# A third result buffer in the second node stage, and 21 of 28 chunks of x rows gathered ahead into a table

**Trace summary.** The page is one execution under the profiler, slowest core; times in us unless marked ns, Lnnn a source line. Parts: engine busy times, 40 slices in busy tenths (PEclk is TensorE's granted clock), DMA queues, the critical chain, the costliest instruction groups (busy, mean ns, idle before and its releaser), DMA issues. The chain is left out here.

```text
span 3544.6 us, 38519 instructions
## 1 busy us (share of the span) xinstructions
PE 1381.6 (39%) x4538; PEld 832.6 (23%) x4538; DVE 2667.6 (75%) x12392; ACT 1820.7 (51%) x7247; POOL 2358.3 (67%) x2420
## 2 busy tenths in 40 slices
PE   0011221002553554555530355577773343333331
PEld 0001010001222541222210122355552111333221
DVE  7886574614997986999978599578875886777775
ACT  0000221502882225888853488488884886555553
POOL 7775775677775537777751577377775775577776
PEclk9997555556777876777765677688886555655665
DMA  2222442223544653444422544355443444556552
GB/s 59 63 53 87 126 134 57 75 77 74 157 144 143 192 148 93 132 130 132 131 85 90 160 152 141 98 150 151 146 136 91 151 155 129 97 99 99 96 100 50
DMA packets 239683, 406.14 MB, mean 115 GB/s; under 512 B 54230, under 2 KB 162444, under 8 KB 238026
## 3 DMA queue, kind: packets, MB, share of 16 engines
q1 hardware_dynamic: 156498, 255.04, 21.1%
q0 software_dynamic: 78208, 140.93, 20.0%
q10 hardware_dynamic: 4856, 8.93, 0.8%
HBM read 230.49 MB, written 177.24 MB: 115 GB/s over the span
## 5 line engine op out<-in xcount | busy, mean ns | idle before, releaser
L1519 POOL DMA_INDIRECT big<-sums,s_dstart_i x392 | 374.8, 956 | 137.6 <-issue 131.5
L2353 POOL DMA_INDIRECT out_rows<-g_result,s_scatter x196 | 207.4, 1058 | 88.9 <-issue 57.7
L1464 POOL DMA_INDIRECT back<-record,edge_of x196 | 190.1, 970 | 90.4 <-issue 57.6
L2685 POOL DMA_INDIRECT v_y<-mixed,dst_gather x196 | 189.7, 968 | 90.5 <-issue 46.9
L2353 POOL DMA_INDIRECT out_rows<-v_result,d_scatter x196 | 196.7, 1004 | 75.2 <-issue 55.4
L910 POOL DMA_INDIRECT gd_ring<-in_x,dst_gather x196 | 185.9, 949 | 91.0 <-issue 57.6
L616 POOL DMA_INDIRECT big<-in_x,src_gather x196 | 190.3, 971 | 67.7 <-issue 61.2
L2396 POOL DMA_INDIRECT big<-mixed_m,src_gather x196 | 187.3, 956 | 67.0 <-issue 59.4
L1107 POOL DMA_INDIRECT big<-hidden,src_start_i x196 | 187.6, 957 | 63.6 <-issue 57.9
L1110 POOL DMA_INDIRECT aj<-hidden_aj,dst_start_i x196 | 187.9, 959 | 59.7 <-issue 58.5
L1648 PE MATMUL psum<-s_space,big 128*128 128x128 f32 x588 | 107.7, 355 | 235.7 <-DVE s_space L1641 157.2
(11 more groups left out here) (638 smaller groups left out, 6726.4 us busy)
## 6 DMA issues: line engine op xcount, KB each, us to landing
zc_x<-in_x SPq DMA_DIRECT2D x38, 625.0 KB
out_rows<-zc_result SPq DMA_DIRECT2D x38, 625.0 KB
zn_x<-in_x SPq DMA_DIRECT2D x36, 625.0 KB
out_rows<-zn_result SPq DMA_DIRECT2D x36, 625.0 KB
sums<-big SPq DMA_DIRECT2D x12, 1848.0 KB, 10.2
hidden<-h_hid SPq DMA_DIRECT2D x28, 462.0 KB
x_dst<-gd_ring SPq DMA_DIRECT2D x28, 448.0 KB
hr_keys<-sorted_keys SPq DMA_DIRECT2D x28, 448.0 KB
```

The lines of the kernel that those rows point to most:

```text
L1464: gp.indirect_dma_start(out=self.B["back"][:, t, :], out_offset=None, in_=self.B["record"], in_offset=bass.IndirectOffsetOnAxis(ap=self.B[ ...
L1519: gp.indirect_dma_start(out=big[:, t, :], out_offset=None, in_=B["sums"][layer], in_offset=bass.IndirectOffsetOnAxis(ap=B["s_dstart_i"][:, ...
L2353: gp.indirect_dma_start(out=B["out"], out_offset=bass.IndirectOffsetOnAxis(ap=B[name][:, t:t + 1], axis=0), in_=result[c % 2][:, g, :], in ...
L2685: gp.indirect_dma_start(out=ys[c % 2][:, g, :], out_offset=None, in_=B["mixed"], in_offset=bass.IndirectOffsetOnAxis(ap=B["dst_start_t"][: ...
```

**Timings so far.**

| what | value |
|---|---|
| time, median of 3 | 3547.96 us |
| the profiled execution's own time | 3546.3 us |
| its span | 3544.6 us |
| VectorE, GpSimd, ScalarE, TensorE busy | 75%, 67%, 51%, 39% of the span |
| x rows gathered for the table (L1492) | 98 transfers, 1059 ns each on GpSimd; 89.5 us idle before them, 46.2 of it until a store to the table had landed |
| result scatters of the second node stage (L2353) | 196 transfers, 1058 ns each; 88.9 us idle before them |
| x rows gathered in the second node stage (L2312) | 98 transfers, 1020 ns each; 77.4 us idle before them |

**Task.**

```python
def hconv(x, W, att, b, row, col):
    xw = x @ W
    logits = leaky_relu((xw @ a_i)[row] + (xw @ a_j)[col], 0.2)
    alpha = segment_softmax(logits, col, N)
    edge_feat = B_inv[:, None] * segment_sum(alpha[:, None] * xw[row], col, N)
    return D_inv[:, None] * segment_sum(alpha[:, None] * edge_feat[col], row, N) + b
...
out1 = prelu(hconv(x, W1, att1, b1, row, col), prelu_a)
out1 = prelu(hconv(out1, W2, att2, b2, row, col) + x, prelu_a)
x = layernorm(x + out1)
...
h = gelu(concatenate([x[src], edge_attr]) @ M1 + mb1)
agg = segment_sum(h @ M2 + mb2, dst, N)
y = (z - mean(z)) * rsqrt(var(z) + EPS) * gamma + beta     # z = x + agg
x = layernorm(x + y)
```

**Patch.**

`SourceRows` is given a list of chunks, now those whose number is no multiple of 4: 21 chunks in place of 14. It gathers them during the first node stage with the same ring of two. The second node stage loads these 21 from the table and gathers the remaining 7 itself. The result has three buffers there in place of two, the third in space that the sorted order of destinations no longer uses; so the loop bodies of VectorE and ScalarE are unrolled by 6 in place of 2 (`turns_of`), and VectorE waits for `z_free` of one chunk earlier. Two scratch areas change places for it.

```diff
+X_BESIDE_W1 = [c for c in range(C) if c % 4 != 0]
+X_BESIDE_SUMS = []
+X_LOADED = sorted(X_BESIDE_W1 + X_BESIDE_SUMS)
...
+def turns_of(size, eng, n, depth, body, tallies=()):
+
+
+    def live(c):
+        return [0 <= c - k < n for k in range(depth + 1)]
+    for c in range(size):
+        body(c, c // 2, c % size, live(c))
+    turns = (n - size) // size
+    with eng.Fori(0, turns, 1) as i:
+        for tally, each in tallies:
+            tally.loop(i, size * each)
+        for k in range(size):
+            body(i * size + (size + k), i * (size // 2) + (size // 2 + k // 2), k, [True] * (depth + 1))
+    for tally, each in tallies:
+        tally.end(turns, size * each)
+    for c in range(size + size * turns, n + depth):
+        body(c, c // 2, c % size, live(c))
...
-        x_src = dram("x_src", [EP // 2, D])
+        x_src = dram("x_src", [len(X_LOADED) * G * P, D])
...
     def gather(self, gp):
-        n = C // 2
-        table = self.B["x_src"].rearrange("(p c g) d -> p c g d", c=n, g=G)
+        n = len(self.chunks)
+        table = x_src_table(self.B)
...
-            gp.dma_start(table[:, k, :, :], self.ring[k % 2][:, :, :]).then_inc(self.kept[k % 2], 16)
-        for k in range(n):
+            gp.dma_start(table[:, X_LOADED.index(self.chunks[k]), :, :], self.ring[k % 2][:, :, :]).then_inc(self.kept[k % 2], 16)
+        for k, c in enumerate(self.chunks):
             wait(gp, self.kept[k % 2], 16 * (k // 2))
             for g in range(G):
-                t = (2 * k + 1) * G + g
+                t = c * G + g
...
-        sources, runs = SourceRows(nc, ctx, B), RunSums(nc, ctx, B, "hr", B["edge_w_space"][:, :].rearrange("p (g r) -> p g r", r=P))
+        sources, runs = SourceRows(nc, ctx, B, "xs", X_BESIDE_W1), RunSums(nc, ctx, B, "hr", B["edge_w_space"][:, :].rearrange("p (g r) -> p g r", r=P))
...
+        result = [sb(f"result{n}", [P, G, D]) for n in range(2)]
+        result.append(B["orders"]["d"]["space"][:, 0:G * D].rearrange("p (g d) -> p g d", d=D))
...
+                slot, ready, made = place % 2, result[place % 3], result[(place + 1) % 3]
...
-                    wait(dve, z_free, c - 3)
+                    wait(dve, z_free, c - 4)
...
-                        ins = vec.scalar_tensor_tensor(out=result[slot][:, g, :], in0=v[slot][:, g, :],
+                        ins = vec.scalar_tensor_tensor(out=made[:, g, :], in0=v[slot][:, g, :],
...
-            turns(dve, C + 1, 3, body, [(fin, 4)])
+            turns_of(6, dve, C + 1, 3, body, [(fin, 4)])
...
-                elif c % 2 == 0:
+                elif c in X_LOADED:
+                    gp.dma_start(xs[c % 2][:, :, :], table[:, X_LOADED.index(c), :, :]).then_inc(x_loaded[c % 2], 16)
+                else:
                     gather(c)
-                else:
-                    gp.dma_start(xs[1][:, :, :], table[:, c // 2, :, :]).then_inc(x_loaded, 16)
```

More of the change, by code:

```diff
@@ L1473, with __init__ @@
 class SourceRows:
[L1476 to L1479, removed]
+    def __init__(self, nc, ctx, B, name, chunks):
+        self.nc, self.B, self.chunks = nc, B, chunks
+        self.ring = [ctx.enter_context(nc.sbuf_tensor(f"{name}_ring{k}", [P, G, D], F32)) for k in range(2)]
+        self.inn, self.kept = ([semaphore(nc, ctx, f"{name}_{n}{k}") for k in range(2)] for n in ("in", "kept"))
     def gather(self, gp):
-        n = C // 2
-        table = self.B["x_src"].rearrange("(p c g) d -> p c g d", c=n, g=G)
+        n = len(self.chunks)
+        table = x_src_table(self.B)
         def keep(k):
             gp.wait_ge(self.inn[k % 2], 16 * G * (k // 2 + 1))
-            gp.dma_start(table[:, k, :, :], self.ring[k % 2][:, :, :]).then_inc(self.kept[k % 2], 16)
-        for k in range(n):
+            gp.dma_start(table[:, X_LOADED.index(self.chunks[k]), :, :], self.ring[k % 2][:, :, :]).then_inc(self.kept[k % 2], 16)
+        for k, c in enumerate(self.chunks):
             wait(gp, self.kept[k % 2], 16 * (k // 2))
             for g in range(G):
-                t = (2 * k + 1) * G + g
+                t = c * G + g
                 self.nc.gpsimd.indirect_dma_start(
@@ L1498, in gather, with x_src_table @@
         for k in range(2):
-            gp.wait_ge(self.kept[k], 16 * (n // 2))
+            gp.wait_ge(self.kept[k], 16 * len(range(k, n, 2)))
+def x_src_table(B):
+    return B["x_src"].rearrange("(p c g) d -> p c g d", c=len(X_LOADED), g=G)
 def conv_nodes(nc, B, layer):
@@ L2094, in second_rows @@
         y_stored, m_stored = [sem(f"y_stored{k}") for k in range(2)], sem("m_stored")
-        x_in, x_loaded = [sem(f"x_in{n}") for n in range(G)], sem("x_loaded")
+        x_in, x_loaded = [sem(f"x_in{n}") for n in range(G)], [sem(f"x_loaded{n}") for n in range(2)]
         attr_cleared, attr_in, edge_w_in = sem("attr_cleared"), sem("attr_in"), sem("edge_w_in")
         scattered = [sem(f"sc{n}") for n in range(G)]
-        runs = RunSums(nc, ctx, B, "gr", None, B["tmp_all"][0:TH, 0:FIXED * P].rearrange("p (a r) -> p a r", r=P))
+        runs = RunSums(nc, ctx, B, "gr", None, B["orders"]["d"]["space"][0:TH, G * D:G * D + FIXED * P].rearrange("p (a r) -> p a r", r=P))
         flipped, y_flipped, ms = (sb(n, [P, G * D]) for n in ("flipped", "y_flipped", "m"))
-        xs, v, ys, result = ([sb(f"{k}{n}", [P, G, D]) for n in range(2)] for k in ("x", "v", "y", "result"))
+        xs, v, ys = ([sb(f"{k}{n}", [P, G, D]) for n in range(2)] for k in ("x", "v", "y"))
+        result = [sb(f"result{n}", [P, G, D]) for n in range(2)]
+        result.append(B["orders"]["d"]["space"][:, 0:G * D].rearrange("p (g d) -> p g d", d=D))
         pre, factor = sb("pre", [P, G, D]), sb("factor", [P, G, D])
@@ L2105, in second_rows, with loaded, gathered @@
         dev, inv = sb("dev", [P, 2, G]), sb("inv", [P, 2, G])
-        dense = B["orders"]["d"]["space"][0:TH, 0:FIXED * P * 3].rearrange("p (a n) -> p a n", a=FIXED)
+        dense = B["tmp_all"][0:TH, 0:FIXED * P * 3].rearrange("p (a n) -> p a n", a=FIXED)
+        def loaded(c):
+            return sum(1 for k in X_LOADED if k <= c and k % 2 == c % 2)
+        def gathered(c):
+            return sum(1 for k in range(c + 1) if k not in X_LOADED)
         block = ctx.enter_context(nc.Block())
@@ L2116, in _, with body @@
             vec.memset(dense[96:TH, FIXED - 1, :], 0.0).then_inc(attr_cleared, 1)
-            def body(c, pair, slot, live):
+            def body(c, pair, place, live):
                 newest, second, third, oldest = live
+                slot, ready, made = place % 2, result[place % 3], result[(place + 1) % 3]
                 other = 1 - slot
@@ L2139, in body @@
                     for g in range(tiles(c - 3)):
-                        ins = vec.tensor_scalar(result[other][:, g, :], result[other][:, g, :], u_mean[:, g:g + 1],
+                        ins = vec.tensor_scalar(ready[:, g, :], ready[:, g, :], u_mean[:, g:g + 1],
                                                 u_inv[:, g:g + 1], ALU.add, ALU.mult)
@@ L2162, in body @@
                     fin.after(ins)
-                    vec.tensor_tensor(result[slot][:, 0:n, :], result[slot][:, 0:n, :], wide(rows_["beta"][:, :], n), ALU.add)
+                    vec.tensor_tensor(made[:, 0:n, :], made[:, 0:n, :], wide(rows_["beta"][:, :], n), ALU.add)
                     vec.tensor_scalar(u_mean[:, :], u_total[:, :], -1.0 / D, B["beta_mean"][:, 0:1], ALU.mult,
@@ L2193, in body @@
                     n = tiles(c)
-                    for arrived in (x_in[0:n], [x_loaded])[slot]:
-                        pe.wait_ge(arrived, pair * 16 + 16)
+                    if c in X_LOADED:
+                        pe.wait_ge(x_loaded[slot], 16 * loaded(c))
+                    else:
+                        for arrived in x_in[0:n]:
+                            pe.wait_ge(arrived, 16 * gathered(c))
                     wait(pe, added, c)
@@ L2220, in _, with body @@
             fin = Finished(act, act_own)
-            def body(c, pair, slot, live):
+            def body(c, pair, place, live):
                 newest, second, third, oldest = live
+                slot, made = place % 2, result[(place + 1) % 3]
                 if second:
@@ L2261, in body @@
                     act.wait_ge(u_up, c - 1)
-                    squares(nc, fin, result[slot], u_mean, [factor[:, g, :] for g in range(n)], u_sq)
+                    squares(nc, fin, made, u_mean, [factor[:, g, :] for g in range(n)], u_sq)
                     nc.scalar.activation(u_dev[:, :], u_sq[:, :], ACT.Sqrt, bias=B["eps"][:, 0:1], scale=1.0 / D)\
@@ L2267, in body @@
                     copy_flipped(ms, 6, m_up, n)
-            turns(act, C + 1, 3, body, [(fin, 2)])
+            turns_of(6, act, C + 1, 3, body, [(fin, 2)])
         @block.sync
@@ L2305, in _ @@
         def _(gp):
-            table = B["x_src"].rearrange("(p c g) d -> p c g d", c=C // 2, g=G)
+            table = x_src_table(B)
             def gather(c):
                 for g in range(G):
```

(12 more changed lines are left out.)

**After the run.** The kernel needs nearly the same time, 0.47% more.

The changed kernel takes 3563.99 us (median of 4 runs, 3561.12 to 3566.74) against 3548.22 us before (4 runs, 3546.59 to 3550.43): 15.8 us more, ratio 1.0047 with a 95% interval of 1.0035 to 1.0058. The profiled execution took 3561.12 us, its span is 3559.4 us.

The account below looks back on a forecast made before the run. The prediction took GpSimd to end the first node stage and a pace of about 14.1 us a chunk to set the second: 58 us more, 30 less, 3548 + 28 = 3576 us; it predicted 3577 us, range 3560 to 3595.

Parts of the forecast that it names:

- The main cause: First node stage: GpSimd, not VectorE, ends the stage, about 60 us later, taken as 58.
- the first term: First node stage: seven more chunks at 13.7 us each cost GpSimd 7 x 13.7 = 96 us.
- that lighter stretch: First node stage after VectorE's part is done: less contention, so 58 us is taken in place of about 60.
- The free time: First node stage: GpSimd, done by about 1291, stands idle until the fixed rows at 1327.13, so 36 us are free.
- The change gives back 30 us in the second stage: Second node stage: the pace falls from 15.3 to about 14.1 us a chunk, so 25 chunks give back 30 us.
- the slower of two averages: Second node stage: GpSimd needs 14.0 us a chunk on average, VectorE 13.8; the pace becomes about 14.1.
- The longer unrolled bodies cost nothing: VectorE and ScalarE: the longer unrolled loop body is taken for nothing, or a microsecond or two.
- The way to the other side: Second node stage: GpSimd held it through unbooked waits; pace some 12.6 us a chunk, 68 us less, 3538 us in all.

**Why the prediction was right.**

The main cause, as forecast: GpSimd's gathers for the table end the first node stage. The seven extra chunks kept GpSimd busy until 270 us into the stage, while VectorE's last instruction ended 222 us in, and the stage grew from 237.8 to 286.3 us. That is more than the 28.9 us that the second stage gives back. With only the 14 chunks gathered and the second stage left as changed, the kernel took 3520.5 us; with a third ring buffer for the gathered rows and nothing left out, 3521.0 us. The change took 3564.0 us; the kernel before took 3548.2 us timed beside the change and 3549.5 us timed beside the other two. Each of the two runs takes the loss away, and the second shows what it was made of: waits of 2.5 to 4.6 us until a store had left a ring of two, 61.5 us in 19 places, all of them gone with three buffers.

Point by point:

- **A chunk costs GpSimd 13.7 us, seven cost 96 us, and 36 us of GpSimd's time are free, so the stage ends 60 us later, taken as 58.** The form of the sum was right, the first term was too large. From the first gather to the last store GpSimd took 185.7 us before and 266.6 after, 80.9 more, or 11.6 a chunk, so 15 us less than the 96. Some 6 of these 15 arose beside VectorE's part, where the stores came 13.35 us apart (1118.11 to 1318.39 is 15 chunks) and not 13.7; with the third result buffer alone the 14 chunks came 13.3 us apart, so the 13.7 of a single execution was itself rough. Some 8 arose in the four chunks from there on (1318.39 to 1365.03, 11.7 each): without VectorE's work a gather took 949 ns in place of 1057 (means), and the wait for a store 2.6 us (7.7 us in 3 waits) in place of 3.4 (53.9 us in 16), while the busy share of the transfer engines fell from 0.63 to 0.26. The prediction had allowed 2 us in all for that lighter stretch. The free time was about as read, so the fixed rows (the stage's last transfers, for rows that cross tiles) went out 45.8 us later than before, counted from the start of the stage. At the barrier behind them GpSimd idled 4.5 us longer, which the prediction did not have, and a gap of 2 us between two of these transfers was gone: 48.5 us in all.
- **The change gives back 30 us in the second stage.** It gave 28.9. VectorE's 36.8 us of waiting for a result buffer vanished, and the pace fell from 15.3 to 13.85 us a chunk, forecast 14.1. Without the idle time behind the stage, GpSimd's part came out 33.5 us shorter, and 4.6 us of that went at the barrier.
- **What makes that gain was only half seen.** The prediction took the slower of two averages, 14.0 us for GpSimd with its shorter list and 13.8 for VectorE without its waits, and did not say what each part of the change would do alone. Measured one at a time, neither does anything: the buffer alone leaves the second stage at 485.0 us (485.5 before), the shorter gathers alone at 487.2. With the buffer alone GpSimd still has 14 scatters and 7 gathers to issue in two chunks, and VectorE's wait moves to the x rows, which reach it through TensorE and ScalarE (its wait for ScalarE's part grew from 41.9 to 69.8 us). With the shorter gathers alone three chunks in four are short for GpSimd and one is long; two buffers tie VectorE to the long one and to every landing, so the spare time is lost in waits. Averages hold here only because a third buffer lets one engine run ahead of the other. The prediction does not give that reason, so that its 30 us came within 1.1 of the measured gain is in part luck.
- **The longer unrolled bodies cost nothing.** The run that keeps them with the buffer alone took 3545.4 us, ratio 0.9992 (0.9980 to 1.0004).
- **The way to the other side,** a second stage at 12.6 us a chunk through waits on GpSimd that are booked elsewhere, did not come: without the buffer wait VectorE stood at 13.85.

The sum then: +48.5 - 28.9 - 4.8 (the three other stretches) = +14.8 us, where 58 - 30 = +28 was forecast. Of the 13 us between them 9.5 is the oversized first term and 4.8 the other stretches, less 1.1 that the second stage gave back too little; why the other stretches were shorter was not tried, and executions of the kernel before spread over 4 us in one set and 12 us in the other. So the measured 3564 us lies near the lower end of the range of 3560 to 3595.

On what a store's wait may depend on, the Trainium skill, "DMA: Bandwidth & Descriptors", section "Latency and other measured facts", says that the fixed part of a transfer is mostly the receipt from device memory, and smaller when that memory is lightly loaded. The trace agrees in direction: 3.4 us (mean of 16) beside the other work, 2.6 us (mean of 3) without it; no run here changed the traffic alone.

**What to carry to other kernels.**

Work moved to an engine that idles in another stage is free only up to that engine's own idle time there, and its price is the pace of its whole chain, waits on its ring included, not its busy time. Here 46 of the 48.5 us of loss hung on a ring of two (the stage took 240.4 us with three buffers, 237.8 before the change); one more buffer turned the change from 0.5% slower into 0.8% faster (3521.0 against 3549.5 us). And where two engines hand chunks to each other and one has chunks of uneven length, shorter work and another buffer can each be worth nothing alone and 29 us together.

**What the runs showed that I had not expected.**

- The shorter gathers alone gained nothing in the second stage (487.2 against 485.5 us), with 49 fewer gathers to issue. The landing of the scatters took up the time: in some 400 us of the stage GpSimd's waits for it were 60.8 us in 16 places, against 20.3 us in 11 before. Why a landing itself took longer to wait for was not tried.
- In that same run the first stage, whose code is that of the changed kernel, took 292.5 us against 286.3, with 69.5 us of waits for a store against 61.5. Each stage time here comes from one profiled execution, so differences of a few us between two kernels' stages are not firm; those of 29 and 46 us are.
- The gap at two barriers is a step. From the end of the first stage to GpSimd's next transfer it idled 4.1 us in the three kernels that gather 14 chunks there, and 8.6, 8.6 and 9.3 in the three that gather 21. Behind the second stage it was 7.6 us with 14 loads and 12.2 in all four kernels with 21. The steps of 4.5 to 5.2 us go with GpSimd's instruction sequence in the stage, longer in one case and shorter in the other; the cause was not tried and stays open.
